# A recommendation tower on one core: thirteen fields looked up by one-hot matmul instead of twelve

### What does this kernel compute?

```python
e = jnp.stack([tbl_0[ids[:, 0]], ..., tbl_25[ids[:, 25]]], axis=1)
T = jnp.concatenate([r_dense[:, None, :], e], axis=1)        # 512 x 27 x 128
Z = jnp.einsum('bnd,bmd->bnm', T, T)
z = Z[:, iu0, iu1]                                            # upper triangle, 351
h = jnp.concatenate([z, r_dense], axis=1)                     # 479
h = jnp.maximum(h @ W_top1 + b_top1, 0.0)                     # 512
h = jnp.maximum(h @ W_top2 + b_top2, 0.0)                     # 256
y = h @ W_top3
```

### Which lines change?

Field 18 (1250 rows, ten chunks) moves from the gathered fields to the end of the one-hot fields: 118 chunks instead of 108, 52 gathers and 52 transposes instead of 56 each. The last group of a tile has one transpose instead of two. The gather numbers at which gathers wait for later steps are moved to the same steps, and the banks are numbered so that the last one-hot field keeps its bank.

```diff
-ONEHOT = [4, 5, 6, 12, 16, 23, 2, 9, 11, 13, 14, 15]
+ONEHOT = [4, 5, 6, 12, 16, 23, 2, 9, 11, 13, 14, 15, 18]
...
-GRAMS_FIRST = {40: 1, 42: 2, 44: 3, 53: 5, 54: 6}
-TILE_ROWS_FIRST = {43: (2, 0), 46: (2, 1), 50: (2, 2), 51: (2, 3)}
-LAYER1_FIRST = {48: 1, 49: 2}
-LAYER2_FIRST = {52: 1}
+GRAMS_FIRST = {38: 1, 39: 2, 41: 3, 50: 5, 51: 6}
+TILE_ROWS_FIRST = {40: (2, 0), 43: (2, 1), 47: (2, 2), 48: (2, 3)}
+LAYER1_FIRST = {45: 1, 46: 2}
+LAYER2_FIRST = {49: 1}
...
         def lookup_bank(i):
 
-            return work[:, i % LOOKUP_BANKS, :]
+            return work[:, (i - K_OH) % LOOKUP_BANKS, :]
```

### What did one profiled run look like?

One profiled execution on the slowest core, in us unless ns is written; L12 is line 12 of the kernel. 1 busy time (PEld: TensorE's weight loads), 2 busy tenths in 40 slices (PEclk: granted clock), 3 DMA queues, 4 the chain that ended last, 5 costly groups with the idle time before them and its releaser, 6 DMA issues.

```text
span 120.6 us, 2626 instructions
## 1 busy us (share of the span) xinstructions
PE 102.4 (85%) x981; PEld 86.7 (72%) x981; DVE 78.8 (65%) x202; ACT 78.6 (65%) x169; POOL 71.2 (59%) x68
## 2 busy tenths in 40 slices
PE   5969797999369999999998586669587988899993
PEld 5947575888158888888886475559476888798990
DVE  5669969995399899999970076655223950249541
ACT  4459978996979999999774076857213944149011
POOL 7577878786788877777877555437565510005000
PEclk9999999999999999999999999999999999999999
DMA  3989868598845687779711211211121120000000
GB/s 97 240 310 379 214 186 268 129 379 309 261 139 133 241 224 213 288 169 394 259 44 44 64 29 35 57 44 37 48 49 44 41 52 3 0 5 13 7 5 1
DMA packets 7413, 16.44 MB, mean 136 GB/s; under 512 B 2124, under 2 KB 3048, under 8 KB 7272
## 3 DMA queue, kind: packets, MB, share of 16 engines
q1 hardware_dynamic: 5368, 12.36, 32.1%
q0 software_dynamic: 1888, 3.71, 11.5%
q10 hardware_dynamic: 144, 0.20, 0.6%
HBM read 16.02 MB, written 0.00 MB: 133 GB/s over the span
## 4 chain that ended last, share of the span: by engine, by line
PE 57%; DMA 14%; issue 13%; DVE 7%; ACT 4%; SPq 4%; DVEq 0%; ACTq 0%
PE work L397 14%; PE work L399 14%; PE work L418 12%; DMA ids_bc<-ids_oh 8%; PE work L364 6%; DMA table<-small 4%; PE tp L383 3%; PE work L457 3%; DVE Zt L499 3%; ACT t_hi L512 3%; SPq L274 2%; DVE Zlow L491 2%; PE work L467 1%; DMA Zt<-Zlow 1%; PE tp L364 1%
## 5 line engine op out<-in xcount | busy, mean ns | idle before, releaser
L347 POOL DMA_INDIRECT rows<-tbl,idx x56 | 67.5, 1205 | 26.8 <-issue 13.4
L397 PE MATMUL work<-hot,t_hi 128*128 128x512 f32 x108 | 43.2, 400 | 5.6 <-DVE hot L651 4.5
L399 PE MATMUL work<-hot,t_lo 128*128 128x512 f32 x108 | 42.1, 390 | 0.0
L651 DVE TENSOR_SCALAR hot<-ids_bc,rownum 128x512 fp32r<-128x512 int32 x87 | 36.3, 481 | 1.2 <-PE work L399 0.7
L397 PEld LDWEIGHTS work<-hot,t_hi 128*128 128x128 f32 x108 | 20.3, 188 | 11.9 <-DVE hot L651 6.2
L418 PE MATMUL work<-XT 128*58 128x52 f32 x512 | 17.5, 218 | 7.0 <-issue 5.5
L399 PEld LDWEIGHTS work<-hot,t_lo 128*128 128x128 f32 x108 | 20.3, 188 | 3.7
L418 PEld LDWEIGHTS work<-XT 128*58 128x58 f32 x512 | 15.5, 132 | 9.5 <-issue 8.1
L622 DVE TENSOR_TENSOR t_lo<-table,t_hi 128x1280 fp32r<-128x1280 f32 (+3 forms) x14 | 16.5, 1182 | 6.0 <-ACT t_hi L512 5.9
L593 ACT COPY XT<-tp 128x512 f32<-128x512 f32 (+1 forms) x16 | 9.9, 645 | 11.8 <-PE tp L383 9.4
L529 ACT ACTIVATE apart<-ids_bc,minus_row 128x512 f32<-128x512 int32 x21 | 15.2, 722 | 2.8 <-DMA ids_bc<-ids_oh 2.8
(11 more groups left out here) (44 smaller groups left out, 57.8 us busy)
## 6 DMA issues: line engine op xcount, KB each, us to landing
table<-small SPq DMA_DIRECT2D x6, 640.0 KB, 6.6
ids_bc<-ids_oh SPq DMA_DIRECT2D x12, 256.0 KB, 4.5
table<-small SPq DMA_DIRECT2D x4, 512.0 KB
w_sb<-w SPq DMA_DIRECT2D x1, 1024.0 KB
rows<-tbl,idx POOLq DMA_INDIRECT x56
table<-small SPq DMA_DIRECT2D x2, 320.0 KB
w_sb<-w SPq DMA_DIRECT2D x1, 512.0 KB
dense_t<-dense SPq DMA_DIRECT2D x1, 256.0 KB
```

What stands on the lines that cost most here:

```text
L347: nc.gpsimd.indirect_dma_start(rows[:, t, place - FIRST, :], None, tbls[f], bass.IndirectOffsetOnAxis(ap=idx[:, t, place - FIRST:place - F ...
L397: nc.tensor.matmul(bank, t_hi[:, i % PARTS, c * D:(c + 1) * D], hot[:, k % HOTS, :], start=c == 0, stop=False)
L399: last = nc.tensor.matmul(bank, t_lo[:, i % PARTS, c * D:(c + 1) * D], hot[:, k % HOTS, :], start=False, stop=c == n - 1)
L651: nc.vector.tensor_scalar(hot[:, k % HOTS, :], ids_bc[:, i % IDS, :], rownum[:, v, c:c + 1], None, ALU.is_equal).then_inc(hot_dve, 1)
```

### How long did it take before?

| | us |
|---|---|
| median of 3 runs | 126.06 |
| the runs | 122.42, 126.06, 126.49 |
| profiled execution, its own time | 122.42 |
| its span | 120.6 |
| granted TensorE clock | full in all slices |

### What happened to the run time?

New time over old: 1.0215, so slower.

| | before | changed |
|---|---|---|
| median of 12 executions, us | 125.21 | 125.26 |
| lowest, highest, us | 122.25, 126.69 | 124.09, 126.17 |
| profiled execution, its time, its span, us | 122.42, 120.6 | 126.17, 124.4 |
| its granted clock | 1.0 | 0.973 |

The ratio is 1.0215, 95% interval 1.0165 to 1.0265: slower, and whether by more than 2% stays open. It compares only the executions within 1.5% of each kernel's fastest, three of before (122.25 to 122.65 us) and nine of the changed kernel (124.09 to 125.60 us). It is not a comparison at one clock: of those three the profiled one ran at full clock, while eight of the nine had a mean granted clock of 0.986. At full clock there is one execution of the changed kernel, 124.09 us, beside the profiled 122.42 us of before: 1.7 us more, 1.4%. The medians of all twelve are the same, 125.21 and 125.26 us.

What follows compares the result with a forecast made beforehand. The prediction took TensorE's gapless one-hot stage as the bound: 126.06 + 4.6 (chunks) + 0.2 (VectorE stall) - 0.6 (transposes, copies) - 1.6 (fewer gram pauses) = 128.7 us, range 125.0 to 131.0.

Steps and rivals of the forecast that it cites:

- Where the kernel is bound, and what a chunk costs: One-hot stage, 34.1 to 65.3 us: TensorE runs without a gap, so ten added chunks cost 4.6 us, all on the path.
- VectorE would cost up to 0.5 us of stall: End of one-hot stage: the new field takes VectorE 5.3 us against TensorE's 4.6, but its 2.2 us lead limits the stall.
- Two ScalarE copies would become shorter: TensorE's chain: two short ScalarE copies shrink, 0.2 us, beside 0.44 us for four removed transposes.
- Gathers make TensorE pause among the small gram matmuls: Gram stage: 14 pauses, 5.5 us, tied to gathers; longer one-hot work lets all 38 early gathers out before gram 0.
- What they give back: Gram stage: fewer pauses return 1.2 to 2 us, with low confidence; 1.6 us in the sum.
- The size of the difference: Whole kernel: + 4.6 + 0.2 - 0.6 - 1.6 us on 126.06; slower by over 2% given 0.55.
- The time itself: Whole kernel: 128.7 us, range 125.0 to 131.0, widened downward for the spread of three runs of before.
- The rival, that pauses would fall by 4.5 us,: Grams: gathers cause most pauses, so about 4.5 us goes and time ends at 123.3 us; faster by over 2% given 0.1.

### Why was the prediction right, with luck in its size: 4.5 us added in full, 2.7 us given back?

The change made the kernel 1.4 to 1.7 us slower at the same granted clock. The main cause is ten more chunks of one-hot matmul on TensorE, 20 matmuls of 0.227 us, 4.5 us, at the end of a stretch in which TensorE never waits. About 2.7 us came back, mainly because fewer gathers ran beside the grams (the stages of 128 small matmuls behind the one-hot stage, one for each batch tile, gram 0 first): from the first gram matmul to the end the changed kernel took 52.2 us, and 52.1 us in a second trace, against 54.9 us in the one trace of before. Less 0.2 us for two transposes that left the one-hot stretch this makes 4.5 - 0.2 - 2.7 = +1.6 us. Executions at full clock differ by 1.7 us (124.09 and 122.42 us) and, when the two kernels ran beside each other again, by 1.4 us (123.43 and 122.01 us).

- **Where the kernel is bound, and what a chunk costs.** The forecast put 4.6 us on the path; it measured 4.5 us. Right. With eight of the ten chunks taken away the one-hot stage became 4.6 us shorter, about 1.0 us of it by a shorter stretch at half clock, and 3.6 us is what eight chunks cost at 0.454 us.
- **VectorE would cost up to 0.5 us of stall, 0.2 us in the sum.** It cost none. Making the masks and one subtraction for a table of ten chunks takes it 5.3 us, more than TensorE's 4.5 us, but it entered with a lead: its last mask was done 2.2 us before TensorE's last one-hot matmul began in the kernel before, and 1.35 us before it in the changed one.
- **Two ScalarE copies would become shorter by 0.2 us in all.** They did not: a copy of 128x128 took 0.38 us on the chain, as one of 128x256 had.
- **Gathers make TensorE pause among the small gram matmuls, and the longer one-hot stage clears gram 0 of them.** This was called a correlation with low confidence. It holds. All 14 pauses before gram matmuls in the kernel before begin within 1.5 us of a gather's start. Without the last tile's gathers that kernel became 2.7% faster (interval 1.3 to 4.1%), and gram 2 ran its 128 matmuls in 3.62 us instead of 5.3 us. With gathers let into gram 0 of the changed kernel, gram 0 took 10.2 us instead of 3.62 us. With two chunks instead of ten, gram 0 took 5.5 us again, as GpSimd was still behind with its list. Gathers ran all through the one-hot stage, where matmuls of 512 columns did not pause.
- **What they give back.** The forecast was 1.6 us, and the part behind the one-hot stage became 2.7 us shorter. This is the term that was mis-sized: gram 0 gave 2.0 us, the top of the 1.2 to 2 us forecast, but gram 1, with two gathers in it instead of four, gave 2.4 us more, which was not in the sum (it took 5.8 us with only two of the ten chunks too, so the longer one-hot stage is not what shortened it), and 1.9 us were lost again between tile 0's dense matmuls and gram 2. Of these about 0.6 us are pauses among the dense matmuls, and 1.4 us a late copy: the last transpose of tile 2 ended at 91.4 us, and ScalarE began to copy it at 92.8 us. In the kernel before the copy began 0.04 us after the transposes' end. The last transposes and their copy, before and then changed:

```profile
88.39 0.38 PE L383 MATMUL tp<-ident,rows 128*128 128x128 f32 x2
88.81 0.38 ACT L593 COPY XT<-tp 128x256 f32<-128x256 f32 x1 [2.29 <-issue]
...
91.12 0.27 PE L383 MATMUL tp<-ident,rows 128*128 128x128 f32 x1
92.82 0.38 ACT L593 COPY XT<-tp 128x128 f32<-128x128 f32 x1 [2.28 <-PE tp L383]
```

  A gather began at 90.69 us, so it looks like a pause that fell on TensorE's signal instead of on a matmul, but that is argued, not shown.
- **The size of the difference.** The forecast was 2.6 us more; the ratio of 1.0215 is 2.7 us. That they agree is luck. The ratio holds about 1 us of clock that was not in the forecast (most of the changed kernel's executions in it had a mean clock of 0.986, the known one of before 1.0), and at full clock the difference is 1.4 to 1.7 us, because too little was given back in the sum.
- **The time itself.** 125.26 us lies at the low end of the range of 125.0 to 131.0 us, 3.4 us under the forecast 128.7 us. The forecast started from a median of 126.06 us, three executions; twelve have a median of 125.21 us, 0.85 us less. Another 1 us is the mis-sized sum. The rest is that the medians of the two kernels do not differ at all, which is a matter of the clock, below.
- **The rival, that pauses would fall by 4.5 us,** did not come about, though its premise holds that gathers cause the pauses: in the changed kernel 2.9 us were left before gram matmuls, and gathers that leave gram 0 run beside something else.

Not in the forecast at all was the granted clock. In both traces of the changed kernel it is at half, 1.2 GHz, from about 33 to 39 us, around a wait of TensorE for masks of 3.1 and 3.0 us, and that cost about 2.5 us of chain. The profiled execution of before has the same wait (3.0 us) and kept 2.4 GHz. In the traces of the five other kernels it also fell once between 71 and 90 us, in four behind pauses of TensorE among the grams and in one behind a wait of 2.6 us among the layers; in the two traces of the changed kernel it did not. The executions whose clock is on record, with their times:

| mean granted clock | before | changed |
|---|---|---|
| 1.0 | 2 (122.01, 122.42 us) | 2 (123.43, 124.09 us) |
| 0.986 | 3 (123.57 to 124.27 us) | 12 (124.84 to 126.03 us) |
| 0.971 to 0.973 | 7 (124.42 to 126.94 us) | 2 (126.17, 126.45 us) |
| 0.959 | 3 (126.26 to 127.56 us) | none |

So at 1.0 and at 0.986 the kernel before is the faster one, but it usually runs at a lower clock (0.973 or less in 10 of 15 executions, against 2 of 16), and in the medians the two effects cancel. That fewer pauses in the gram stage keep the clock up would fit, but the only trace of before is one at full clock, so where its clock falls is not shown. The Trainium skill, TensorE: Matmul & The Clock Gate, section "What's actually happening", has the same two levels, 1.2 and 2.4 GHz; here the same matmul took 0.43 and 0.23 us.

What in a gather stops TensorE is not settled. The gathers' 44 to 64 GB/s can't be it by sheer volume, as the one-hot stage ran without pauses at about 200 GB/s. The gram stage differs in that TensorE takes 256 instructions (128 matmuls and their weight loads) in 3.62 us, 71 per us, against 4 in 0.454 us, 9 per us, in the one-hot stage. The Trainium skill, Runtime: NRT & Kernel Launch, section "Instruction fetch mechanics", says that an engine's instructions are brought in by a DMA queue of their own in blocks of 256 and that this is mostly hidden. A fetch that waits behind gathers would fit the stage, but the trace of before speaks against it. Its instruction queues moved 13 packets in the whole span, for 14 pauses in the gram stage alone:

```profile
q8 instruction: 8, 0.13, 0.4%
q14 instruction: 5, 0.04, 0.1%
```

None of these packets ran between 52.2 and 70.3 us, while TensorE paused three times in gram 0 (from 67.38, 68.08 and 68.67 us) and went on each time. In the changed kernel one of 16 KB ran at 73.82 us, inside the gram 0 that did not pause.

### What carries over to other kernels?

A gather moved into one-hot matmuls costs TensorE its matmuls in full when that stage is bound by TensorE; here 10 chunks were 4.5 us, while four transposes in a row take only 0.44 us. Price the gathers too by what they do to others while they run: a stage of many small matmuls lost 0.3 to 1.1 us at a pause although nothing waited for the gathered rows, so finish gathers beside large matmuls and take them out of stages with small ones. Holding them back only moves the pauses to the next such stage, so count them over the whole tail and not in the stage that was cleared. And compare two kernels at the same granted clock before you trust a difference of one or two per cent: here the answer was 1.2 to 1.4% at full clock, 2.15% between the fastest executions and nothing between medians.

### What did the runs show of the hardware that I had not expected?

- Pauses are not additive. In the changed kernel gathers let into gram 0 made it 6.6 us longer: about 3 us of pauses, nearly 2 us because its last 72 matmuls ran at half clock, and the rest in short runs of matmuls between pauses. In the kernel before, with four gathers held back out of gram 0, seven in a row made gram 1 take 14.2 us instead of 8.1 us. With 49 matmul instructions in 10.5 us, 4.56 us busy, the granted clock was 0.71 in the stretch and 0.56 in the next.
- A wait of about 3 us in the one-hot stage, with the same work before it, was followed by full clock in one trace and by a stretch at half clock in six (two of them with about 6 us of work in it). In the eighth trace the wait was 2.4 us, and the clock stayed full.
